# Attention 0 of a two-layer kernel: a pipeline two slots deeper, two banks of turned probabilities, one context bank copied by ScalarE

## The chip, the cores and the metric

The kernel runs on one core of a Trainium2 chip. The core has TensorE (PE, with its weight loads as PEld), VectorE (DVE), ScalarE (ACT), GpSimd (POOL) and SyncE (SP), which issues the DMAs here. Each engine works through its own instructions in order; engines wait for each other through semaphores. TensorE writes only into PSUM, eight banks of 512 fp32 columns. The metric is the device time of one execution in microseconds.

## The reference, cut to what matters

Two layers run one after the other on 1024 tokens of width 256. Each adds attention times a gated feed-forward to the residual. The change is in the attention of layer 0:

```python
q = apply_rope(rmsnorm((x @ Wq + bq) per head, qn_w), pos)          # 16 heads of 128
w = softmax((x @ Wc + bc) in chunks of 16 tokens)                   # 64 compressed entries
entries = sum over a chunk of w * x
ck, cv = apply_rope(rmsnorm(entries @ Wk + bk, kn_w), ends), entries @ Wv + bv
cs = where(block_end <= pos, q @ ck.T * scale, -1e9)
attn = softmax(concat([cs, q @ sink_k * scale]))                    # 64 entries + 1 sink
ctx_c = attn[..., :64] @ cv + attn[..., 64:] * sink_v
lk, lv = apply_rope(rmsnorm(x @ Wlk + blk)), x @ Wlv + blv          # per head
ls = where(0 <= pos_q - pos_k <= 128, q @ lk.T * scale, -1e9)
ctx_l = softmax(ls) @ lv
out = concat over heads(0.5 * (ctx_c + ctx_l)) @ Wo + bo
```

So each query has two softmaxes, one over a local window of at most 129 keys and one over 64 compressed entries and a sink, and the two contexts are averaged.

## The kernel before

The kernel is one program of blocks: layer norm and routing, the 32 experts of layer 0, attention 0 (from about 264 to 722 us of the profile), then layer 1 in one block (its projections, maxima, scores and values, to the end). All instructions are written out by hand, engine by engine, so the order on each engine is the order in the code.

Attention 0 works on units of (head h, tile t of 128 tokens), 16 x 8 = 128 units, one per slot. In slot t of `step(i, p)` each engine does its part of several units, each a fixed number of slots (a lag) behind the projection. `lagged(i, t, lag)` names the unit. The stations of a unit are:

- `project` (L712, TensorE): six matmuls of 384 columns give q, k and v of a tile in one of two banks `B_PJ`. The fp32 product is made of three products of upper and lower parts of weights and input, which is why the weights are split: `upper_weights` (L882, ScalarE), `lower_weights` (L797, VectorE).
- `bias` (L792, VectorE) adds the bias out of PSUM into `RAW`, which holds two heads.
- Twice a head, for four tiles at a time: `square` (L890, ScalarE), `square_sums` (L802 to L808, VectorE), `scale` (L77 to L966, GpSimd: thirteen small steps for the reciprocal root, then the scaling of q and k and the products with the sine), `rope` (L816, L820, VectorE).
- `turn` (L721, TensorE, lag 1): two transposes of q and k; `copy_qk` (L896, ScalarE) takes them to SBUF.
- `scores` (L730 to L734, TensorE, lag 2): the mask through the identity, the local scores of at most 256 columns, the compressed ones of 65, in one of two banks `B_S`.
- `maxima` (L826, L827, VectorE) and `exps` (L904, L906, ScalarE), both in the same slot as the scores. The exponentials go to `PB`, two buffers of 321 columns, with the sums in `LS`.
- `normalise` (L833 to L836, VectorE, lag 3): a reciprocal and two scalings, each with the factor 0.5.
- `turn_p` (L741, L742, TensorE, lag 4): up to three transposes of the probabilities into the one bank `B_PT`; `copy_pt` (L914, L915, ScalarE, same slot, after `exps`) takes them to `PT0`, two buffers.
- `values` (L753, L755, TensorE, lag 5): up to two local products and the compressed one, into one of two banks `B_CTX`, one for each half of a head (four units).
- `copy_ctx` (L841, VectorE, lag 6, every fourth slot) takes a bank to `CTXT`.

Within a slot TensorE does project, turn, scores, turn_p, values. ScalarE does copy_qk, exps, copy_pt and then, in some slots, squares or upper weights. VectorE does normalise, bias, rope (t = 0 and 4), maxima, copy_ctx, sums of squares (t = 4 and 0), lower weights (t = 6). SyncE loads the next head's weights when the lower weights of the head before are made, the bias row once a head's last bias is done, and a sink row.

Unit 0 of a head has no tile to its left, so it has one local part instead of two.

Of the kernel before, what the change touches and what calls it, by code (L numbers as in the profile page):

```python
# [87 lines left out]
def build(nc, din, dout):  # L88
    with ExitStack() as ctx:
# [16 lines left out]
        MASK1 = sb("MASK1", [P, P], BF16)  # L106
        MASKW = sb("MASKW", [P, 512], BF16)
# [17 lines left out]
        CW = sb0("CW", [P, KT, 2 * HD0])  # L125
        CHK = sb0("CHK", [P, P // RB])
        ENT = sb0("ENT", [P, KT, C0])
# [22 lines left out]
        def layer_norm(tag, XN, XNT, with_loads):  # L150
# [5 lines left out]
            with nc.Block() as block:  # L156
                if with_loads:
                    @block.sync
                    def _(sp):
# [4 lines left out]
                        load(sp, MASK1[:].bitcast(U16), din["mask1"])  # L164
                        load(sp, MASKW[:].bitcast(U16), din["mask1w"])
# [266 lines left out]
        sbm = allocator(moe)  # L432
        WGH, WGL = sbm("WGH", [P, 2, KT, QKV], FR), sbm("WGL", [P, 2, KT, QKV], FR)
# [227 lines left out]
        RS = sba("RS", [P, 8, 2])  # L661
        SW = sba("SW", [P, 512])
        PB = sba("PB", [P, 2, WIDTH0])
# [3 lines left out]
        sum_link = sem("sum0_link")  # L667
# [9 lines left out]
        LAG_TURN, LAG_SCORES, LAG_TURN_P, LAG_VALUES = 1, 2, 4, 5  # L677
        B_PJ, B_QK, B_S, B_PT, B_CTX = 0, 2, 3, 5, 6
# [8 lines left out]
        with nc.Block() as block:  # L687
# [17 lines left out]
            def _(pe):  # L705
# [31 lines left out]
                def turn_p(h, t):  # L737
                    pe.wait_ge(p_ready, T * h + t + 1)
                    ge(pe, pt_ready, T * h + t)
                    for a in range(0 if t else 1, 2):  # L740
                        nc.tensor.transpose(PS[:, B_PT, a * P:(a + 1) * P], PB[:, t % 2, a * P:(a + 1) * P], ID[:])  # L741
                    nc.tensor.transpose(PS[0:C0 + 1, B_PT, 2 * P:3 * P], PB[:, t % 2, 2 * P:WIDTH0],  # L742
                                        ID[:]).then_inc(p_turned, 1)

                def values(h, p, t):
# [3 lines left out]
                    if t % 4 == 0:  # L749
                        ge(pe, ctx_copied, 2 * h + t // 4 - 1)  # L750
                    out = PS[:, B_CTX + t // 4, (t % 4) * P:(t % 4 + 1) * P]
# [31 lines left out]
            def _(dve):  # L783
# [39 lines left out]
                def maxima(h, t):  # L823
                    s, u = t % 2, T * h + t
                    dve.wait_ge(scored, u + 1)
                    v.tensor_reduce(MX[:, s, 0:1], PS[:, B_S + s, 0:2 * P], AX, ALU.max, negate=True)  # L826
                    v.tensor_reduce(MX[:, s, 1:2], PS[:, B_S + s, 2 * P:WIDTH0], AX, ALU.max,  # L827
                                    negate=True).then_inc(maxed, 1)

                def normalise(h, t):  # L830
                    s, u = t % 2, T * h + t
                    dve.wait_ge(expd, u + 1)
# [6 lines left out]
                def copy_ctx(h, f):  # L839
                    dve.wait_ge(ctx_done, T * h + 4 * f + 4)  # L840
                    v.tensor_copy(CTXT[:, h, f * 512:(f + 1) * 512], PS[:, B_CTX + f, :]).then_inc(ctx_copied, 1)  # L841
# [24 lines left out]
                lower_weights(0, 0)  # L866
                step(0, 0)
# [10 lines left out]
            def _(act):  # L878
# [21 lines left out]
                def exps(h, t):  # L900
                    s, u = t % 2, T * h + t
                    act.wait_ge(maxed, u + 1)
                    ge(act, p_turned, u - 1)
                    nc.scalar.activation(PB[:, s, 0:2 * P], PS[:, B_S + s, 0:2 * P], ACT.Exp, bias=MX[:, s, 0:1],  # L904
                                         accum_out=LS[:, s, 0:1])
                    nc.scalar.activation(PB[:, s, 2 * P:WIDTH0], PS[:, B_S + s, 2 * P:WIDTH0], ACT.Exp,  # L906
                                         bias=MX[:, s, 1:2], accum_out=LS[:, s, 1:2]).then_inc(expd, 1)

                def copy_pt(h, t):
# [4 lines left out]
                    nc.scalar.activation(PT0[:, s, lo:2 * P], PS[:, B_PT, lo:2 * P], ACT.Copy)  # L914
                    nc.scalar.activation(PT0[0:C0 + 1, s, 2 * P:3 * P], PS[0:C0 + 1, B_PT, 2 * P:3 * P],  # L915
                                         ACT.Copy).then_inc(pt_ready, 1)

                def step(i, p):
                    for t in range(T):
                        h, u = lagged(i, t, LAG_TURN)  # L920
                        if real(h, H0):
                            copy_qk(h, u)
                        h, u = lagged(i, t, LAG_SCORES)
                        if real(h, H0):
                            exps(h, u)
                        h, u = lagged(i, t, LAG_TURN_P)
                        if real(h, H0):
# [983 lines left out]
```

## Time and profile before

| | |
|---|---|
| median of 3 runs | 1505.22 us (1501.69 to 1508.51) |
| profiled execution | 1504.77 us, its span 1503.0 us |
| granted clock of TensorE, mean | 0.977 of full speed |
| busy in the span: TensorE, VectorE, ScalarE, GpSimd | 1376.8, 997.5, 660.2, 466.1 us |

The rows name an engine, a line of the code (L741), an operation, the tile written and the tiles read. A wait is idle time of an engine directly before an instruction, put down to the instruction that released it. Matmuls are pipelined: the duration of one overlaps the next one's, so the time a matmul costs in a dense stream is the distance between starts.

### The profile page before, as it was taken

What the parts mean: (1) busy time and instruction counts of PE and PEld (TensorE: products, weight loads), DVE (VectorE), ACT (ScalarE), POOL (GpSimd) and SP (SyncE); (2) the same over time, 40 slices, a digit from 0 to 9 for tenths busy, and PEclk for the clock granted to TensorE, in tenths of its full rate; (3) what the DMA queues carried; (4) which work ended last, traced back from release to release, by engine and by line L of the source; (5) the groups of instructions that cost most, each with busy time, mean ns of one, the idle gap of its engine ahead of it and who ended that gap; (6) DMA issues with size and microseconds to landing.
All of it is one profiled execution on the core that took longest, in us unless ns stands there. A gap on an engine that the chain in (4) does not pass through costs nothing. (4 is left out here: it accounts for less than half of the span.)

```text
span 1503.0 us, 25721 instructions
## 1 busy us (share of the span) xinstructions
PE 1376.8 (92%) x7171; PEld 1064.0 (71%) x7171; DVE 997.5 (66%) x2481; ACT 660.2 (44%) x1776; POOL 466.1 (31%) x1097
## 2 busy tenths in 40 slices
PE   4789999699999999998997999999999999999999
PEld 4678888688888888887875656565556565656577
DVE  5545554588888888887256586867676767676511
ACT  2223332355555555555003455454546454545520
POOL 2231311355445544553111122223232323231130
PEclk7889999899999999999998999999999999999999
DMA  6634340110010010100100002010101010101000
GB/s 187 159 84 122 96 108 0 32 33 17 16 31 16 16 31 16 31 0 1 45 4 1 17 15 59 16 31 16 31 14 32 8 38 8 32 13 43 23 22 21
DMA packets 48759, 55.84 MB, mean 37 GB/s; under 512 B 17720, under 2 KB 43408, under 8 KB 48688
## 3 DMA queue, kind: packets, MB, share of 16 engines
q1 hardware_dynamic: 48688, 55.04, 13.2%
q8 instruction: 27, 0.44, 0.1%
q14 instruction: 44, 0.36, 0.1%
HBM read 53.45 MB, written 1.31 MB: 36 GB/s over the span
## 5 line engine op out<-in xcount | busy, mean ns | idle before, releaser
L1227 PE MATMUL PS<-PT,V 128*65 128x512 f32 (+3 forms) x768 | 290.0, 486 | 7.2 <-DVE BIG L1496 3.7
L1668 ACT ACTIVATE PT<-PS 128x512 f32<-128x512 f32 (+3 forms) x384 | 185.5, 490 | 250.9 <-PE PS L1194 247.8
L1192 PE MATMUL PS<-QH,KHL 128*128 128x512 f32 (+3 forms) x384 | 198.9, 518 | 0.0
L1799 POOL TENSOR_SCALAR_AFFINE_SELECT PT<-PT 128x128 f32<-128x128 f32 x256 | 88.8, 354 | 350.1 <-ACT PT L1668 349.5
L1446 DVE CUSTOM_DVE_ANT_0 PS<-PS,MASKW 128x128 f32<-128x128 f32 (+3 forms) x256 | 126.0, 496 | 93.2 <-PE PS L1208 74.3
L1227 PEld LDWEIGHTS PS<-PT,V 128*65 128x65 f32 x768 | 98.4, 137 | 94.1 <-issue 45.4
L1208 PE MATMUL PS<-KHL,QH 128*128 128x512 f32 (+3 forms) x384 | 137.9, 360 | 8.4 <-DVE MN L1446 5.3
L904 ACT ACTIVATE PB<-PS,MX 128x256 f32<-128x256 f32 x128 | 60.9, 476 | 183.4 <-DVE MX L827 183.4
L1194 PE MATMUL PS<-QL,KH 65*128 65x512 f32 (+3 forms) x384 | 133.3, 348 | 0.0
L1787 POOL TENSOR_TENSOR TMP<-RAW,T 128x160 f32<-128x160 f32 x128 | 67.6, 550 | 162.7 <-DVE RAW L1462 98.6
L1450 DVE TENSOR_REDUCE MN<-PS 128x1 f32<-128x512 f32 x128 | 87.5, 684 | 30.7 <-PE PS L1208 30.7
L609 DVE TENSOR_TENSOR BIG<-BIG 128x512 f32<-128x512 f32 x48 | 39.3, 818 | 99.5 <-ACT BIG L578 90.4
L712 PE MATMUL PS<-WRH,XH 128*128 128x384 f32 x256 | 98.3, 384 | 5.1 <-DVE WRL L797 4.3
L1240 PE MATMUL PS<-WR,XNT 128*128 128x384 f32 x256 | 97.5, 507 | 4.1 <-DVE RAW L1462 3.9
L1192 PEld LDWEIGHTS PS<-QH,KHL 128*128 128x128 f32 x384 | 72.8, 190 | 37.2 <-issue 18.1
L1194 PEld LDWEIGHTS PS<-QL,KH 65*128 65x128 f32 x384 | 73.0, 190 | 30.2 <-issue 14.3
L1692 ACT ACTIVATE QH<-PS 64x512 fp32r<-64x512 f32 x128 | 75.3, 588 | 33.9 <-PE PS L1263 32.1
L1208 PEld LDWEIGHTS PS<-KHL,QH 128*128 128x128 f32 x384 | 73.5, 192 | 22.9 <-DVE MN L1446 8.9
L578 ACT ACTIVATE BIG<-PS 128x512 f32<-128x512 f32 x48 | 28.7, 598 | 137.9 <-PE PS L545 137.9
L712 PE MATMUL PS<-WRH,XL 128*128 128x384 f32 x256 | 88.0, 344 | 0.0
L712 PE MATMUL PS<-WRL,XH 128*128 128x384 f32 x256 | 87.7, 343 | 0.0
L741 PE MATMUL PS<-ID,PB 128*128 128x128 f32 x240 | 49.8, 284 | 30.5 <-ACT PT L915 28.3
(239 smaller groups left out, 3441.5 us busy)
## 6 DMA issues: line engine op xcount, KB each, us to landing
WR<-in_w SPq DMA_DIRECT2D x24, 384.0 KB, 3.3
ROWS<-reciprocals SPq DMA_DIRECT2D x32, 256.0 KB, 3.5
BIG<-routing_weights SPq DMA_DIRECT2D x16, 384.0 KB, 5.4
BR<-in_b SPq DMA_DIRECT2D x24, 192.0 KB, 3.4
BIG<-routing_weights SPq DMA_DIRECT2D x16, 256.0 KB, 4.9
BIG<-in_gate_t SPq DMA_DIRECT2D x8, 384.0 KB, 5.5
BIG<-in_up_t SPq DMA_DIRECT2D x8, 384.0 KB, 6.0
BIG<-in_down_t SPq DMA_DIRECT2D x8, 384.0 KB, 6.4
```

The source lines that it names most:

```text
L712: ins = nc.tensor.matmul(PS[:, B_PJ + t % 2, 0:QKV], a[:, k, t * P:(t + 1) * P], w[:, p, k, :], start=(k == 0 and x == 0), stop=(k == KT - ...
L1192: nc.tensor.matmul(bank, KHL[:, p, j * P:(j + 1) * P], QH[:, hh, first:first + w], start=True, stop=False)
L1194: ins = nc.tensor.matmul(bank, KH[:, p, j * P:(j + 1) * P], QL[:, hh, first:first + w], start=False, stop=True)
L1208: nc.tensor.matmul(bank, QH[:, hh, t * P:(t + 1) * P], KHL[:, p, first:first + w], start=True, stop=True).then_inc(m_scored, 1)
L1227: ins = nc.tensor.matmul(PS[0:HD1 + 1, B_O, first - half * 512:512], V1[:, p, j, :], PT[:, at:at + w], start=(j == 0), stop=end)
L1240: ins = nc.tensor.matmul(PS[:, bank, 0:QKV], XNT[:, k, t * P:(t + 1) * P], WR1[:, p, k, :], start=(k == 0), stop=(k == KT - 1))
L1446: v.tensor_tensor_reduce(out=bank, in0=bank, in1=MASKW[:, 512 - w:512], scale=-1.0, scalar=-FAR, op0=ALU.add, op1=ALU.min, accum_out=dst). ...
L1450: v.tensor_reduce(dst, bank, AX, ALU.max, negate=True).then_inc(m_reduced, 1)
L1668: nc.scalar.activation(PT[:, at:at + w], PS[:, B_ST + c % 3, 0:w], ACT.Exp).then_inc(expd, 1)
L1692: nc.scalar.activation(QH[rows, slot, b * 512:b * 512 + 512], PS[0:HD1, B_PJ if b else B_T, :], ACT.Copy).then_inc(q_upper, 1)
L1787: ins = g_.tensor_tensor(y[:, :, 32 * b:32 * b + 32], x[:, :, 32 * (1 - b):32 * (1 - b) + 32], S1T[:, t:t + 1, 32 * b:32 * b + 32].to_broa ...
L1799: g_.affine_select(out=x, in_=x, pattern=[[1, P]], compare_op=ALU.is_ge, fill=zero, base=0, channel_multiplier=-1).then_inc(kept, 1)
```

## The change

- The lags become 2 (turn), 3 (scores), 5 (normalise), 6 (turn_p) and 7 (values).
- Turned probabilities get two banks (5 and 6); the context has one bank (7) in place of two, and ScalarE copies it, with the factor 0.5, ahead of everything else in slots 3 and 7. Values of units 0 and 4 wait until the half before is copied.
- `PB` has four buffers of 384 columns, set to zero once by GpSimd. The compressed part is turned and copied with all 128 rows, so one copy does the work of two. One multiplication by a broadcast pair of reciprocals replaces the two scalings.
- On ScalarE the copy of turned probabilities comes before the exponentials. Upper weights move from slot 4 to 2. On VectorE rope comes first in slots 1 and 5, normalise after maxima, lower weights move from slot 6 to 3.
- Two small tensors move into the expert stage's memory, an unused mask and its load go, and the mask of layer 1 is loaded in layer 1's block.

```diff
-        RS = sba("RS", [P, 8, 2])
+        RS = sba("RS", [P, 2, 4])
-        PB = sba("PB", [P, 2, WIDTH0])
+        NPB = 4
+        PB = sba("PB", [P, NPB, 3 * P])
-        LAG_TURN, LAG_SCORES, LAG_TURN_P, LAG_VALUES = 1, 2, 4, 5
-        B_PJ, B_QK, B_S, B_PT, B_CTX = 0, 2, 3, 5, 6
+        LAG_TURN, LAG_SCORES, LAG_NORMALISE, LAG_TURN_P, LAG_VALUES = 2, 3, 5, 6, 7
+        B_PJ, B_QK, B_S, B_PT, B_CTX = 0, 2, 3, 5, 7
...
                 def turn_p(h, t):
                     pe.wait_ge(p_ready, T * h + t + 1)
-                    ge(pe, pt_ready, T * h + t)
-                    for a in range(0 if t else 1, 2):
-                        nc.tensor.transpose(PS[:, B_PT, a * P:(a + 1) * P], PB[:, t % 2, a * P:(a + 1) * P], ID[:])
-                    nc.tensor.transpose(PS[0:C0 + 1, B_PT, 2 * P:3 * P], PB[:, t % 2, 2 * P:WIDTH0],
-                                        ID[:]).then_inc(p_turned, 1)
+                    ge(pe, pt_ready, T * h + t - 1)
+                    for a in range(0 if t else 1, 3):
+                        ins = nc.tensor.transpose(PS[:, B_PT + t % 2, a * P:(a + 1) * P],
+                                                  PB[:, t % NPB, a * P:(a + 1) * P], ID[:])
+                    ins.then_inc(p_turned, 1)
...
                     if t % 4 == 0:
-                        ge(pe, ctx_copied, 2 * h + t // 4 - 1)
-                    out = PS[:, B_CTX + t // 4, (t % 4) * P:(t % 4 + 1) * P]
+                        ge(pe, ctx_copied, 2 * h + t // 4)
+                    out = PS[:, B_CTX, (t % 4) * P:(t % 4 + 1) * P]
...
                 def normalise(h, t):
...
-                    v.reciprocal(RS[:, s, :], LS[:, s, :]).then_inc(recip_link, 1)
+                    v.reciprocal(RS[:, s, :].rearrange("p (a b) -> p a b", a=2),
+                                 LS[:, t % 4, :].unsqueeze(2).to_broadcast([P, 2, 2])).then_inc(recip_link, 1)
                     dve.wait_ge(recip_link, u + 1)
-                    v.tensor_scalar(PB[:, s, 0:2 * P], PB[:, s, 0:2 * P], RS[:, s, 0:1], 0.5, ALU.mult, ALU.mult)
-                    v.tensor_scalar(PB[:, s, 2 * P:WIDTH0], PB[:, s, 2 * P:WIDTH0], RS[:, s, 1:2], 0.5,
-                                    ALU.mult, ALU.mult).then_inc(p_ready, 1)
+                    v.tensor_tensor(x, x, RS[:, s, 0:3].unsqueeze(2).to_broadcast([P, 3, P]),
+                                    ALU.mult).then_inc(p_ready, 1)
...
                 def step(i, p):
                     for t in range(T):
-                        h, u = lagged(i, t, LAG_SCORES + 1)
-                        if real(h, H0):
-                            normalise(h, u)
+                        if t % 4 == 1 and real(i - 1, H0):
+                            rope(i - 1, 1 - p, t // 4)
                         if real(i, H0):
                             bias(i, p, t)
-                        if t == 0 and real(i - 1, H0):
-                            rope(i - 1, 1 - p, 0)
-                        if t == 4 and real(i - 1, H0):
-                            rope(i - 1, 1 - p, 1)
                         h, u = lagged(i, t, LAG_SCORES)
                         if real(h, H0):
                             maxima(h, u)
-                        h, u = lagged(i, t, LAG_VALUES + 1)
-                        if u % 4 == 3 and real(h, H0):
-                            copy_ctx(h, u // 4)
+                        h, u = lagged(i, t, LAG_NORMALISE)
+                        if real(h, H0):
+                            normalise(h, u)
                         if t == 4 and real(i, H0):
                             square_sums(i, p, 0)
-                        if t == 6 and real(i + 1, H0):
+                        if t == 3 and real(i + 1, H0):
                             lower_weights(i + 1, 1 - p)
...
+                dve.wait_ge(pb_set, 1)
...
                     act.wait_ge(maxed, u + 1)
-                    ge(act, p_turned, u - 1)
+                    ge(act, p_turned, u + 1 - NPB)
...
                     lo = 0 if t else P
-                    nc.scalar.activation(PT0[:, s, lo:2 * P], PS[:, B_PT, lo:2 * P], ACT.Copy)
-                    nc.scalar.activation(PT0[0:C0 + 1, s, 2 * P:3 * P], PS[0:C0 + 1, B_PT, 2 * P:3 * P],
-                                         ACT.Copy).then_inc(pt_ready, 1)
+                    nc.scalar.activation(PT0[:, s, lo:3 * P], PS[:, B_PT + s, lo:3 * P], ACT.Copy).then_inc(pt_ready, 1)
+
+                def copy_ctx(h, f):
+                    act.wait_ge(ctx_done, T * h + 4 * f + 4)
+                    nc.scalar.activation(CTXT[:, bass.ds(h, 1), f * 512:(f + 1) * 512],
+                                         PS[:, B_CTX, :].unsqueeze(1), ACT.Copy, scale=0.5).then_inc(ctx_copied, 1)
 
                 def step(i, p):
                     for t in range(T):
+                        h, u = lagged(i, t, LAG_VALUES + 1)
+                        if u % 4 == 3 and real(h, H0):
+                            copy_ctx(h, u // 4)
                         h, u = lagged(i, t, LAG_TURN)
                         if real(h, H0):
                             copy_qk(h, u)
+                        h, u = lagged(i, t, LAG_TURN_P)
+                        if real(h, H0):
+                            copy_pt(h, u)
                         h, u = lagged(i, t, LAG_SCORES)
                         if real(h, H0):
                             exps(h, u)
-                        h, u = lagged(i, t, LAG_TURN_P)
-                        if real(h, H0):
-                            copy_pt(h, u)
                         if t == 3 and real(i, H0):
                             square(i, p, 0)
-                        if t == 4 and real(i + 1, H0):
+                        if t == 2 and real(i + 1, H0):
                             upper_weights(i + 1, 1 - p)
...
+                g.memset(PB[:], 0.0).then_inc(pb_set, 1)
...
-                        load(sp, MASK1[:].bitcast(U16), din["mask1"])
-                        load(sp, MASKW[:].bitcast(U16), din["mask1w"])
...
+                sp.dma_start(MASKW[:].bitcast(U16), din["mask1w"]).then_inc(mask1_loaded, 16)
...
+                    dve.wait_ge(mask1_loaded, 16)
```

## Rows read from the trace of the kernel before

**Rows 1.** Busy us (instructions) by engine in a stretch; last: granted clock, DMA share, GB/s.
```profile
354.40:627.40 273.00, 249.84 (x1730) 231.13 (x1730) 232.18 (x610) 153.98 (x612) 136.69 (x390) 1.00 0.08 22
```
**Rows 2.** Copies of upper weights: the third by time (start, length), then all sixteen.
```profile
299.48 0.84 ACT L882 ACTIVATE WRH<-WR 128x768 fp32r<-128x768 f32 x1
...
L882 ACT ACTIVATE WRH<-WR x16: 829/844/849, 264.0 to 654.6; 128x768 fp32r<-128x768 f32 x16
```
**Rows 3.** Timeline of TensorE (start, length): first projections of three slots.
```profile
454.88 0.42 PE L712 MATMUL PS<-WRH,XH 128*128 128x384 f32 x1
...
457.89 0.42 PE L712 MATMUL PS<-WRH,XH 128*128 128x384 f32 x1
...
460.81 0.42 PE L712 MATMUL PS<-WRH,XH 128*128 128x384 f32 x1
```
**Rows 4.** Waits from 354.4 to 627.4: us in total, times, longest.
```profile
PE PS L741 <- ACT PT L915: 16.3, 35, 0.7
PE PS L721 <- DVE ROT L820: 4.7, 15, 0.4
```
**Rows 5.** Timeline of all engines around the slot at 460.81; idle time before in brackets.
```profile
459.77 0.55 DVE L792 TENSOR_TENSOR RAW<-PS,BR 128x384 f32<-128x384 f32 x1
...
460.23 1.22 DVE L816 TENSOR_TENSOR ROT<-RAW,TAB 128x1024 f32<-128x1024 f32 x1
...
462.09 0.42 DVE L826 TENSOR_REDUCE MX<-PS 128x1 f32<-128x256 f32 x1
...
462.56 1.21 DVE L802 TENSOR_REDUCE NRM<-TMP 128x8 f32<-128x1024 f32 x1
...
462.67 0.47 ACT L904 ACTIVATE PB<-PS,MX 128x256 f32<-128x256 f32 x1 [1.83 <-DVE MX L827]
...
463.43 0.27 ACT L914 ACTIVATE PT<-PS 128x128 f32<-128x128 f32 x1
...
464.00 0.41 PE L741 MATMUL PS<-ID,PB 128*128 128x128 f32 x2 [0.59 <-ACT PT L915]
...
464.09 0.16 DVE L833 RECIPROCAL RS<-LS 128x2 f32<-128x2 f32 x1
...
464.72 0.55 DVE L792 TENSOR_TENSOR RAW<-PS,BR 128x384 f32<-128x384 f32 x1
```
**Rows 6.** Timeline: the last projection and the last copy of a context bank.
```profile
687.20 0.34 PE L712 MATMUL PS<-WRH,XL 128*128 128x384 f32 x1
...
720.87 0.69 DVE L841 COPY BIG<-PS 128x512 f32<-128x512 f32 x1 [3.19 <-PE PS L755]
```
**Rows 7.** Groups by line, 354.4 to 627.4: busy us, mean ns, idle before.
```profile
L792 DVE TENSOR_TENSOR RAW<-PS,BR 128x384 f32<-128x384 f32 x80 | 43.9, 548 | 0.0
L835 DVE TENSOR_SCALAR PB<-PB,RS 128x256 f32<-128x256 f32 x80 | 36.6, 457 | 2.8
L836 DVE TENSOR_SCALAR PB<-PB,RS 128x65 f32<-128x65 f32 x80 | 25.4, 317 | 0.0
L797 DVE TENSOR_TENSOR WRL<-WR,WRH 128x768 fp32r<-128x768 f32 x10 | 15.5, 1548 | 0.0
```
**Rows 8.** Timelines of GpSimd and VectorE at the start of attention 0.
```profile
275.44 0.20 POOL L77 TENSOR_TENSOR NRM<-NRM,NC 128x8 f32<-128x8 f32 x1 [11.23 <-DVE NRM L808]
...
276.20 0.95 DVE L797 TENSOR_TENSOR WRL<-WR,WRH 128x768 fp32r<-128x768 f32 x1
...
276.29 0.93 POOL L81 TENSOR_TENSOR NRM<-NRM,NC 128x8 f32<-128x8 f32 x1
...
283.65 1.23 DVE L816 TENSOR_TENSOR ROT<-RAW,TAB 128x1024 f32<-128x1024 f32 x1 [4.46 <-POOL SW L966]
```
**Rows 9.** Timeline of TensorE at the start: two turns of queries, idle time before.
```profile
285.66 0.69 PE L721 MATMUL PS<-ID,ROT 128*128 128x128 f32 x2 [6.08 <-DVE ROT L820]
...
297.96 0.44 PE L721 MATMUL PS<-ID,ROT 128*128 128x128 f32 x2 [2.76 <-DVE ROT L820]
```
**Rows 10.** DMA of the bias row (L474): us from issue to landing.
```profile
DMA to landing us min/median/max: 3.1/3.2/6.3
```

More of the change, by code:

```diff
@@ L105, in build @@
         IDB = sb("IDB", [P, P], BF16)
-        MASK1 = sb("MASK1", [P, P], BF16)
-        MASKW = sb("MASKW", [P, 512], BF16)
         BOB = sb("BOB", [P, D])
@@ L432, in build @@
         sbm = allocator(moe)
+        CW = sbm("CW", [P, KT, 2 * HD0])
+        ENT = sbm("ENT", [P, KT, C0])
         WGH, WGL = sbm("WGH", [P, 2, KT, QKV], FR), sbm("WGL", [P, 2, KT, QKV], FR)
@@ L666, in build @@
         squared, summed, nrm_link, swapped = sem("squared0"), sem("summed0"), sem("norm0_link"), sem("swapped0")
-        sum_link = sem("sum0_link")
+        sum_link, pb_set = sem("sum0_link"), sem("pb0_set")
         rope_link, roped, turned, qkt_ready = sem("rope0_link"), sem("roped0"), sem("turned0"), sem("qkt_ready0")
@@ L823, in maxima @@
                 def maxima(h, t):
-                    s, u = t % 2, T * h + t
+                    s, u, b = t % 4, T * h + t, B_S + t % 2
                     dve.wait_ge(scored, u + 1)
-                    v.tensor_reduce(MX[:, s, 0:1], PS[:, B_S + s, 0:2 * P], AX, ALU.max, negate=True)
-                    v.tensor_reduce(MX[:, s, 1:2], PS[:, B_S + s, 2 * P:WIDTH0], AX, ALU.max,
+                    v.tensor_reduce(MX[:, s, 0:1], PS[:, b, 0:2 * P], AX, ALU.max, negate=True)
+                    v.tensor_reduce(MX[:, s, 1:2], PS[:, b, 2 * P:WIDTH0], AX, ALU.max,
                                     negate=True).then_inc(maxed, 1)
@@ L831, in normalise @@
                     s, u = t % 2, T * h + t
+                    x = PB[:, t % NPB, :].rearrange("p (a n) -> p a n", a=3)
                     dve.wait_ge(expd, u + 1)
-                    v.reciprocal(RS[:, s, :], LS[:, s, :]).then_inc(recip_link, 1)
+                    v.reciprocal(RS[:, s, :].rearrange("p (a b) -> p a b", a=2),
+                                 LS[:, t % 4, :].unsqueeze(2).to_broadcast([P, 2, 2])).then_inc(recip_link, 1)
                     dve.wait_ge(recip_link, u + 1)
-                    v.tensor_scalar(PB[:, s, 0:2 * P], PB[:, s, 0:2 * P], RS[:, s, 0:1], 0.5, ALU.mult, ALU.mult)
-                    v.tensor_scalar(PB[:, s, 2 * P:WIDTH0], PB[:, s, 2 * P:WIDTH0], RS[:, s, 1:2], 0.5,
-                                    ALU.mult, ALU.mult).then_inc(p_ready, 1)
-                def copy_ctx(h, f):
-                    dve.wait_ge(ctx_done, T * h + 4 * f + 4)
-                    v.tensor_copy(CTXT[:, h, f * 512:(f + 1) * 512], PS[:, B_CTX + f, :]).then_inc(ctx_copied, 1)
+                    v.tensor_tensor(x, x, RS[:, s, 0:3].unsqueeze(2).to_broadcast([P, 3, P]),
+                                    ALU.mult).then_inc(p_ready, 1)
                 def step(i, p):
                     for t in range(T):
-                        h, u = lagged(i, t, LAG_SCORES + 1)
-                        if real(h, H0):
-                            normalise(h, u)
+                        if t % 4 == 1 and real(i - 1, H0):
+                            rope(i - 1, 1 - p, t // 4)
                         if real(i, H0):
                             bias(i, p, t)
-                        if t == 0 and real(i - 1, H0):
-                            rope(i - 1, 1 - p, 0)
-                        if t == 4 and real(i - 1, H0):
-                            rope(i - 1, 1 - p, 1)
                         h, u = lagged(i, t, LAG_SCORES)
@@ L900, in exps @@
                 def exps(h, t):
-                    s, u = t % 2, T * h + t
+                    s, u, b = t % 4, T * h + t, B_S + t % 2
+                    x = PB[:, t % NPB, :]
                     act.wait_ge(maxed, u + 1)
-                    ge(act, p_turned, u - 1)
-                    nc.scalar.activation(PB[:, s, 0:2 * P], PS[:, B_S + s, 0:2 * P], ACT.Exp, bias=MX[:, s, 0:1],
+                    ge(act, p_turned, u + 1 - NPB)
+                    nc.scalar.activation(x[:, 0:2 * P], PS[:, b, 0:2 * P], ACT.Exp, bias=MX[:, s, 0:1],
                                          accum_out=LS[:, s, 0:1])
-                    nc.scalar.activation(PB[:, s, 2 * P:WIDTH0], PS[:, B_S + s, 2 * P:WIDTH0], ACT.Exp,
+                    nc.scalar.activation(x[:, 2 * P:WIDTH0], PS[:, b, 2 * P:WIDTH0], ACT.Exp,
                                          bias=MX[:, s, 1:2], accum_out=LS[:, s, 1:2]).then_inc(expd, 1)
@@ L1021, in build @@
         KC = sb1("KC", [P, HPG])
+        MASKW = sb1("MASKW", [P, 512], BF16)
         WO1A = sb1("WO1A", [P, NPAIR // 2, D])
@@ L1065, in build @@
         summed_o, used_o, link_o, x_new = sem("out0_summed"), sem("out0_used"), sem("out0_link"), sem("out0_x_new")
-        bo1_loaded, f1_loaded = sem("bo1_loaded"), sem("f1_loaded")
+        bo1_loaded, f1_loaded, mask1_loaded = sem("bo1_loaded"), sem("f1_loaded"), sem("mask1_loaded")
         out_summed, out_gated, out_link, out_based, out_ready, out_stored = (
@@ L1887, in layouts @@
     out["mask0"] = bf16_bits(mask0.reshape(P, T * WIDTH0))
-    out["mask1"] = bf16_bits(np.where(k <= r, np.float32(0), far))
-    out["mask1w"] = np.concatenate([np.zeros((P, 512 - P), np.uint16), out["mask1"]], 1)
+    out["mask1w"] = np.concatenate([np.zeros((P, 512 - P), np.uint16), bf16_bits(np.where(k <= r, np.float32(0), far))], 1)
     out["cos0"], out["sin0"] = rope_tables(np.arange(S), ROPE0 // 2, HD0 - ROPE0, ROPE0)
```

2 lines of the change are left out of this document (removed).

## Prediction

> **What bounds the kernel now.** I read the busy time by stage first. In ten heads in the middle of attention 0, TensorE is busy 249.8 of 273.0 us at the full granted clock, VectorE 232.2, ScalarE 154.0, GpSimd 136.7 [rows 1]. So TensorE leads, but VectorE, at 23.2 us a head, is close behind, and TensorE's busy time overstates its need, since matmuls overlap. The period of a head comes from the copies of the upper weights, one a head: from 299.48 to 654.6 us there are 13 heads, 27.3 us each [rows 2].
>
> What TensorE needs without a wait is read from start to start of its slots. Between the first projections at 454.88 and 457.89 nothing waits: 3.01 us is a full slot. The next, to 460.81, lacks one 128-column pass and takes 2.92 [rows 3], so a pass is about 0.1. Unit 0 of a head has no left neighbour and lacks five passes (one transpose, two for a value product, two for half a score product). A head without waits is 8 x 3.01 - 0.5 = 23.6 us; 3.7 us a head are lost to waits.
>
> The list of waits says where: 16.3 us over the ten heads before the transposes of probabilities (L741), on ScalarE's copy of the previous ones (L915), and 4.7 us before the transposes of queries (L721), on the rope [rows 4]. They look smaller than 37 us since each also costs the overlap with the matmul before it. The slot at 460.81 shows the chain: VectorE does the rope at 460.23, so the maxima start only at 462.09; ScalarE, in order, starts the exponentials at 462.67 and only then the copy (463.43); TensorE, with one bank for turned probabilities, waits until 464.00 [rows 5]. The copy's own input had long been there. The bound is an order: rope, maxima, exponentials, copy, next transpose, inside a slot.
>
> **The change, part by part.**
> *Lags, buffers, order on ScalarE.* The second bank lets a transpose wait for the copy of two units before, and the copy goes ahead of the exponentials. Queries are turned two slots behind, with the rope one slot earlier than its turn. Probabilities are normalised two slots after their exponentials. Each link that closed within a slot gets one slot more, so the 3.7 us a head can go, if nothing else is late.
>
> *VectorE.* The copies of the context bank leave it (two a head, 0.69 us each by the last one [rows 6]). Two scalings, 457 + 317 ns, become one multiplication of 384 columns. The nearest row of a tensor_tensor with 384 columns is the bias add, 548 ns [rows 7]; it reads PSUM, the new one only SBUF. Lower end: 0.55. Upper end: the subtraction of weights, two SBUF inputs too, took 0.95 us with little on GpSimd [rows 8] and 1548 ns on average in the stage [rows 7]; 0.55 x 1.63 = 0.90. I take 0.65: GpSimd's wide work covers about a third of a head. VectorE then needs 23.2 - 1.4 - 8 x 0.12 = 20.8 us a head (20.0 to 22.8), below TensorE's 23.6.
>
> *ScalarE.* Two copies of a context half come to it; per slot two copies (to 65 and to 256 columns) become one. At 154.0 / 10 = 15.4 us a head the sum has room either way. But it is in order, and there is now one context bank: the values of units 0 and 4 wait until the previous half is copied, and that copy heads ScalarE's slots 3 and 7, with the query copy, the probability copy and the exponentials queued behind it. I walk VectorE from slot 0, by the starts in rows 5: maxima 0.47, rope 1.86, bias 0.46, sums of squares 1.53, normalise 0.63. Scores are done 2.3 us into slot 0 (an estimate: the projections, two transposes and the scores come first); 2.3 + 0.47 + 0.63 + 1.53 (sums) + 1.86 (rope) + 0.46 + 0.47 + 0.63 (slot 1) + 0.46 + 0.47 (slot 2) = 8.8, with start-up and release between engines about 9.4, 0.4 us into slot 3. Behind it ScalarE does 0.76 of exponentials (462.67 to 463.43 [rows 5]), 0.84 of upper weights [rows 2] and the copy, 0.69 by VectorE's row: 2.7. TensorE wants the bank at 2.15. I charge 0.6 us a head (0 to 0.6 taken as the bounds). In slot 7 the same walk ends before the values. A head comes to 24.2 us, 3.1 less; 14 heads give 43.
>
> *Transposes.* The third has 128 stationary columns instead of 65. The same 128 columns stream; only the weight load, beside the matmul before it, is longer. Between nothing and one pass (0.1 x 112 slots = 11 us); I take nothing.
>
> *Start.* TensorE waited 6.08 us for the first rope and 2.76 for the second [rows 9]. The sums for the second half now come ahead of that rope on VectorE, so GpSimd can go straight on and the 2.76 goes; a projection (over a third of a slot) fits into the first wait, and the slots after lose some of the steady waits. I take 6 us (3 to 8). The memset of the probability buffers on GpSimd, for which VectorE waits, lies in 11.23 us in which GpSimd has nothing [rows 8]; with TensorE two projections ahead it costs nothing up to some 4 us, then one for one, once.
>
> *End.* From the last projection (687.20) to the last copy (720.87) are 34 us [rows 6]. Two more slots stand there, but of transposes and values alone, and the waits of those slots shrink: 3 us gained, between 6 gained and 4 lost.
>
> *Weights and loads.* On ScalarE and VectorE the split of weights moves to slots 2 and 3, ahead of the squares on ScalarE. SyncE still issues the bias row only after a head's last bias; it lands in 3.1 to 6.3 us [rows 10], and two slots plus the place at the end of slot 2 give about 8. The weights before it and the sink row behind it have more. Two loads fewer in the first block and one more at the start of attention 1, whose reader comes after all of a group's projections: nothing, within 1 us either way.
>
> **Sum.** 43 + 6 + 3 = 52 us. The profiled execution took 1504.77 us (span 1503.0, 1.8 around it), 0.45 under the median of the runs, 1505.22. Forecast 1504.8 - 52 = 1452 us.
>
> **The rivals.**
> *GpSimd's chain becomes late.* From its first step at 275.44 to the rope that waited for it at 283.65 are 8.2 us, and in it a step of 8 columns took 0.93 us while a two-input subtraction ran on VectorE at 276.20 [rows 8]. In the new order the rope of the other half (1.9 us) and some four normalisations (0.55 to 0.90) fall into it: about 7.5 + 1.9 + 2 to 3 = 11.4 to 12.4 us, where four slots leave about 11.6. For it: the 0.93. Against: not each of the thirteen steps meets one. Late by 1 us, twice a head, with the bias queued behind the rope: 28 us back, 1480. The Trainium skill, SBUF — State Buffer, Who interferes with whom, states the mechanism as an exclusive lock between a two-input operation on VectorE and reads of GpSimd, where the loser stands still. The 0.93 us agrees.
> *VectorE stays a bound.* At its upper end it needs 22.8 of 23.6; of the 4.1 us a head in which it is not busy now, half stays. 22.8 + 2.1 = 24.9 a head, 0.7 more than I charge, and with the slots that then miss their bias perhaps twice that: 1462 to 1472.
> *Nothing moves.* If the wait only changes its name, because slots 0 and 1 load VectorE by 3 to 4 us and everything is queued on that, the head stays near 27: 1500 to 1508. The two slots of slack between exponentials and use speak against it.
> *Slower.* The single context bank. Each lateness of ScalarE now stops TensorE at units 0 and 4, and the copy holds all that is queued behind it. If that closes a loop (values late, copy late, exponentials late, maxima late), both waits grow. From 1.9 us each (52 / 28) the gain is gone; at 2.4 each 1452 + 28 x 2.4 = 1519 us. Against it: the walk gives 0.6 and 0.
>
> **How the numbers follow.** Forecast (1440 to 1460): 0.60. VectorE bound (to 1472): 0.15. GpSimd late (1480): 0.12. More than forecast, under 1440: 0.05. No change: 0.04. Slower: 0.04. Range: the forecast with no charge for the bank (8 us) and the best ends of start and end (4 us) gives 1440 below; above, 1476, inside the GpSimd case, leaves out about 0.17. 0.5% (7.5 us) is about what a measurement can tell from no change; faster by more: 0.92.
>
> **What would show it.** Right: the copies of upper weights 24.0 to 24.4 us apart; no wait of L741's successor on the copy of probabilities; a wait of values on the new copy in ScalarE, once a head, near 0.6 us; the merged multiplication at 0.55 to 0.75 us. Wrong: a head at 25 us or more; VectorE waiting for GpSimd before the rope; waits of a projection for the bias; waits of values above 1 us.

## The result, and the profile after

The changed kernel takes 1531.13 us (median of 4 runs, 1529.82 to 1533.96) against 1505.22 for the kernel before: ratio 1.0175, 95% interval 1.0141 to 1.0210, slower by some 26 us. The 1505.22 is the median of three runs; a fourth, in a slower state, took 1597.61 us and is left out. Forecast were 1452 us. The profiled execution took 1530.16 us, its span is 1528.1 (before: 1503.0).

The same stretch of attention 0 as in [rows 1], busy us by engine, after:

```profile
354.40:627.40 273.00, 234.54 (x1578) 213.07 (x1577) 193.82 (x468) 148.30 (x502) 155.46 (x356) 1.00 0.07 20
```

In equal time the trace has 1578 matmuls of TensorE where it had 1730, and VectorE, which was to become lighter, is now idle for 79 us instead of 41. The clock is at full speed in both. The copies of upper weights, as in [rows 2], after:

```profile
L872 ACT ACTIVATE WRH<-WR x16: 836/840/848, 261.6 to 670.8; 128x768 fp32r<-128x768 f32 x16
```

The fourth of them starts at 311.1, the sixteenth at 670.8: 12 heads of 30.0 us, where a head took 27.3. The list of waits for the stretch of [rows 4], after (total, times, longest):

```profile
DVE RAW L789 <- PE PS L752: 75.9, 46, 2.7
PE PS L718 <- DVE ROT L817: 20.9, 18, 1.2
...
PEld PS L738 <- DVE PB L834: 15.9, 37, 0.6
...
PE PS L738 <- DVE PB L834: 10.6, 36, 0.4
PE PS L750 <- ACT BIG L909: 6.8, 9, 0.8
```

The first row is new; before, the bias (L792, now L789) waited for no values. It waits now for the last matmul of the values (L752), 8 us a head, in five of a head's eight slots. The wait on ScalarE's copy of probabilities, 16.3 us before, is gone, as intended; in its place TensorE waits for VectorE, for the rope and for the normalisation (L834). Two slots in the middle, from 453.84 and from 458.85, show how, after (start, length, idle before):

```profile
451.11 0.56 DVE L789 TENSOR_TENSOR RAW<-PS,BR 128x384 f32<-128x384 f32 x1 [2.62 <-PE PS L752]
...
452.73 1.21 DVE L799 TENSOR_REDUCE NRM<-TMP 128x8 f32<-128x1024 f32 x1
...
453.84 0.43 PE L709 MATMUL PS<-WRH,XH 128*128 128x384 f32 x1
...
456.27 0.44 PE L718 MATMUL PS<-ID,ROT 128*128 128x128 f32 x2 [1.13 <-DVE ROT L817]
...
457.88 0.55 PE L738 MATMUL PS<-ID,PB 128*128 128x128 f32 x3 [0.43 <-DVE PB L834]
...
458.71 0.39 PE L752 MATMUL PS<-PT,CV 65*128 65x128 f32 x2
...
458.85 0.42 PE L709 MATMUL PS<-WRH,XH 128*128 128x384 f32 x1
...
459.22 0.56 DVE L789 TENSOR_TENSOR RAW<-PS,BR 128x384 f32<-128x384 f32 x1 [1.40 <-PE PS L752]
...
460.36 0.74 DVE L834 TENSOR_TENSOR PB<-PB,RS 128x384 f32<-128x384 f32 x1
...
461.16 0.55 PE L738 MATMUL PS<-ID,PB 128*128 128x128 f32 x3 [0.25 <-DVE PB L834]
...
462.50 0.68 PE L750 MATMUL PS<-PT,RAW 128*128 128x128 f32 x4 [0.80 <-ACT BIG L909]
...
463.17 0.42 PE L709 MATMUL PS<-WRH,XH 128*128 128x384 f32 x1
...
463.54 0.56 DVE L789 TENSOR_TENSOR RAW<-PS,BR 128x384 f32<-128x384 f32 x1 [2.44 <-PE PS L752]
```

Read the second slot as a ring. The values end (459.10), which lets the bias start (459.22); maxima and normalisation stand behind the bias on VectorE; the transposes (461.16) need the normalisation; the next values stand behind the transposes on TensorE, and in this slot wait another 0.80 us for ScalarE's copy of the context bank (462.50); and only then may the next bias start (463.54). From projection to projection 4.32 us pass instead of 3.01.

In the slot before, which takes 5.01 us, more stands behind the bias (451.11): maxima, normalisation, the sums of squares (452.73) and the rope, for which the turn of the queries waits until 456.27; the normalisation is late too (457.88). The ring does not close everywhere. By the starts of projections, slots 2, 3 and 6 of a head take about 5.0, 4.3 and 4.9 us, slot 7 3.4 to 3.5, and the other four 3.0 to 3.2. The rope stands in VectorE's slots 1 and 5, right ahead of the turns of slots 2 and 6.

Why the bias waits is in a line that the diff does not touch. `RAW` holds the projected tiles of two heads, 16 tiles, and the values read them. Before the bias of (i, t) overwrites the tile of (i-2, t), the values of unit (i-2, t+1), the last reader, must be done: `ge(dve, ctx_done, T * (h - 2) + min(t + 2, T))`. `lagged` counts a lag from the head before, so a `LAG_VALUES` of 7 puts the values 8 + 7 = 15 slots behind their projection: unit (i-2, t+1) has its values in slot t of step i, as the last work of the very slot whose projection the bias is to take (in slot 7 one slot before). At 5 they were done two slots earlier.

The stage's own arithmetic closes: from the first projection (263.5) to the last (713.6) 450.1 us, before 265.9 to 687.2, 421.3: 28.8 more. The third head's first projection starts at 297.80, before at 308.09. So the first two heads, which overwrite nothing, gained 7.8 us, and the 14 others lost 36.7, 2.6 each. The span grew by 25.1: of the 28.8, a first projection that came earlier takes back 2.5, the stage's end 0.5 and the other stages the rest.

### The profile page after: what moved, and what is told of

Same layout as the page of the kernel before. It is cut to its first block and busy times, and to the rows that moved or that the text cites. A ratio compares the mean times of both kernels' runs of the same rounds, so it can differ in the third digit from the quotient of the medians.

```text
span 1528.1 us, 25494 instructions
## 1 busy us (share of the span) xinstructions
PE 1382.5 (90%) x7171; PEld 1063.4 (70%) x7171; DVE 970.1 (63%) x2321; ACT 674.1 (44%) x1680; POOL 520.5 (34%) x1098
## 5 line engine op out<-in xcount | busy, mean ns | idle before, releaser
L789 DVE TENSOR_TENSOR RAW<-PS,BR 128x384 f32<-128x384 f32 x128 | 70.8, 554 | 121.8 <-PE PS L752 114.0
L605 DVE TENSOR_TENSOR BIG<-BIG 128x512 f32<-128x512 f32 x48 | 42.5, 885 | 97.3 <-ACT BIG L574 88.3
L77 POOL TENSOR_TENSOR NRM<-NRM,NC 128x8 f32<-128x8 f32 x32 | 33.9, 1060 | 161.9 <-DVE NRM L805 161.9
L718 PE MATMUL PS<-ID,ROT 128*128 128x128 f32 x256 | 51.0, 281 | 41.2 <-DVE ROT L817 41.0
```

The source lines that it names most:

```text
L789: v.tensor_tensor(RAW[:, p, t, :], PS[:, B_PJ + t % 2, 0:QKV], BR[:, p, :], ALU.add).then_inc(biased, 1)
```

## Experiments

A head's time in the table is read like the 30.0 above, from the copies of upper weights. Medians are of 4 runs, of 2 for "no wait of the bias" and of 10 for "the same, no wait of the bias" and "maxima, bias, normalise". The three kernels without the bias's wait leave out the use of the projected values in the local context; they show what the wait costs and could not be used.

| kernel | median us | before | ratio (95%) | head, us |
|---|---|---|---|---|
| after | 1531.13 | 1505.22 | 1.0175 (1.0141 to 1.0210) | 30.0 |
| no wait of the bias | 1459.70 | 1505.48 | 0.9699 (0.9676 to 0.9721) | 24.7 |
| lags one less | 1476.24 | 1505.48 | 0.9801 (0.9781 to 0.9821) | 25.7 |
| bias last | 1465.46 | 1505.48 | 0.9744 (0.9722 to 0.9767) | 25.0 |
| kernel before, two slots deeper | 1604.38 | 1505.48 | 1.0677 (1.0645 to 1.0710) | 34.1 |
| the same, no wait of the bias | 1507.84 | 1506.35 | 1.0016 (1.0003 to 1.0028) | 27.3 |
| normalise, maxima, bias | 1465.83 | 1505.84 | 0.9743 (0.9722 to 0.9764) | 25.2 |
| maxima, bias, normalise | 1502.01 | 1506.35 | 0.9976 (0.9964 to 0.9988) | 27.7 |
| lags one less, bias last | 1476.38 | 1505.84 | 0.9813 (0.9792 to 0.9835) | 25.7 |
| bias last, one bank of turned probabilities | 1466.51 | 1505.84 | 0.9740 (0.9718 to 0.9763) | 25.0 |
| bias last, exponentials first | 1473.06 | 1505.84 | 0.9791 (0.9768 to 0.9814) | 25.5 |
| bias last, two scalings | 1461.28 | 1506.35 | 0.9714 (0.9692 to 0.9737) | 24.8 |
| no wait of the bias, two scalings | 1456.17 | 1504.08 | 0.9680 (0.9664 to 0.9696) | 24.5 |

My theory was the ring above. Its rivals were causes that the prediction had feared: the single context bank, the normalisation's new form with the load of VectorE, and GpSimd's chain.

**No wait of the bias** (after, with one operand of the values and one wait changed):

```diff
-                        nc.tensor.matmul(out, RAW[:, p, t - 1 + a, 2 * HD0:3 * HD0], PT0[...],
+                        nc.tensor.matmul(out, WO0[:, t - 1 + a, 0:HD0], PT0[...],
...
-                    ge(dve, ctx_done, T * (h - 2) + min(t + 2, T))
```

> The changed kernel, with the local values read from a fixed weight tile (the output weights of this layer) in place of the projected values, so that nothing of RAW is read late, and with the bias's wait for the values of the head before last taken out. Everything else stands. The kernel therefore leaves out the use of the projected values. Theory 1 (the bias waits for the values of its own slot, since RAW holds two heads and the values now come 15 slots after the projection): the waits of the bias on L752 go, a head falls from 30.0 us to 24 to 25, the time to 1445 to 1470 us. Theory 2 (GpSimd is held up by VectorE's two-input work, the rope comes late): the wait of the bias goes but the rope stays late, a head stays above 27 us, 1495 us or more. Theory 3 (the single context bank): the wait of values on the copy grows, a head above 27 us.

Measured: 1459.70 us, 24.7 us a head. Its waits between 354 and 660 us:

```profile
PEld PS L738 <- DVE PB L833: 10.4, 24, 0.5
PE PS L738 <- DVE PB L833: 7.1, 24, 0.4
...
PE PS L718 <- DVE ROT L816: 1.5, 1, 1.5
...
PE PS L750 <- ACT BIG L908: 0.2, 1, 0.2
```

One wait carries the whole loss and all but 8 us of the missing gain: all other parts of the change stand as they were, and the kernel is 3% faster than before. The waits on the context bank (0.2) and on the rope (once) are all but gone with it, so they were followers and not causes.

**Lags one less** (normalise 4, turn_p 5, values 6):

```diff
-        ... LAG_NORMALISE, LAG_TURN_P, LAG_VALUES = 2, 3, 5, 6, 7
+        ... LAG_NORMALISE, LAG_TURN_P, LAG_VALUES = 2, 3, 4, 5, 6
```

> The changed kernel with lags 2, 3, 4, 5, 6 in place of 2, 3, 5, 6, 7: normalise, turn_p and values one slot earlier, all else as changed. Theory 1: the values that the bias waits for are those of the slot before, so the wait is over when its projection ends; a head 24 to 25.5 us, 1450 to 1475 us. Theory 2 (rope late through GpSimd): a head stays at 27 us or more, 1495 us or more. Theory 3 (context bank): the relation of values and copy is the same, 1495 us or more.

Measured: 1476.24 us. With the values one slot earlier the bias waits for no values any more. The change pays with less depth.

**Bias last** (the depth kept, the wait moved behind what must not stand behind it):

```diff
-                        if real(i, H0):
-                            bias(i, p, t)
                         h, u = lagged(i, t, LAG_SCORES)
...
                             normalise(h, u)
+                        if real(i, H0):
+                            bias(i, p, t)
```

> The changed kernel with the bias moved behind maxima and normalise in VectorE's slot; lags and waits stand. Theory 1: the wait for the values of the slot is over, or nearly, when VectorE comes to it, and nothing queued behind it but the rope of the next slot; a head 24.5 to 26.5 us, 1455 to 1490 us. Theory 2 or 3: 29 us a head or more, 1515 us or more.

Measured: 1465.46 us. Now the bias still needs the values of its slot, but what TensorE needs of VectorE in that time is already done. Its list of waits, 354 to 660 us, has no bias on values, and on TensorE:

```profile
PE PS L718 <- DVE ROT L817: 7.4, 18, 1.0
...
PE PS L738 <- DVE PB L834: 0.2, 1, 0.2
```

The normalisation is late once; what is left is the rope, for which a turn waits 18 times in some 12 heads. Slots 2 and 6 take 3.6 and 3.7 us, the other six 2.8 to 3.0.

**The kernel before, two slots deeper** (depth alone, none of the other edits):

```diff
-        LAG_TURN, LAG_SCORES, LAG_TURN_P, LAG_VALUES = 1, 2, 4, 5
+        LAG_TURN, LAG_SCORES, LAG_TURN_P, LAG_VALUES = 3, 4, 6, 7
```

> The kernel before with all its lags two larger (3, 4, 6, 7 for turn, scores, turn_p, values, normalise 5), nothing else: two context banks, one bank of turned probabilities, the old orders. Theory 1: the depth alone makes the bias wait for its slot's values, and slows the kernel before by 2 us a head or more: 1530 to 1590 us. Theories 2 and 3 (the new orders and the single bank cost the time): 1500 to 1512 us.

Measured: 1604.38 us, 34.1 us a head. Waits, 354 to 660 us:

```profile
PE PS L741 <- ACT PT L915: 69.7, 57, 2.6
DVE RAW L792 <- PE PS L755: 50.9, 59, 1.7
```

The same ring is longer here: behind the bias stand the rope (in two slots of a head), maxima, exponentials, the copy of probabilities on ScalarE and the next transposes. With the other parts of the change the ring has fewer links, and a head takes 30.0 us.

**The same without the bias's wait** (the two edits of the first experiment):

> The kernel before with lags two larger, the local values read from a fixed weight tile instead of the projected values, and the bias's wait for the values taken out, so the use of the projected values is left out. If the whole loss of the deeper kernel before (1604 us) is the bias's wait: 1500 to 1515 us, that is the kernel before and two slots of filling. If depth costs by another way too (weights, sinks, end of the pipeline): 1530 us or more.

Measured: 1507.84 us, 27.3 us a head, the old time (ratio 1.0016). So of the loss of 99 us by depth this wait is all but 1.5, and depth by itself gains nothing either. The old bound, the order of exponentials and copy within a slot, stays at this depth: the transposes' wait for the copy is 34.2 us there between 354 and 660, and was 18.5 in the kernel before.

**Which of the works behind the bias matters.** Normalise first, then maxima, then bias:

> The changed kernel with VectorE's slot in the order rope, normalise, maxima, bias. Normalise needs the exponentials of two slots before, so it fills the time in which VectorE waits for scores in the run with the bias last. Theory 1 (the order on VectorE around the bias's wait is all that is lost): a head falls below the 25.0 us of that run, to 24.0 to 24.8, 1448 to 1462 us. If TensorE's own work or ScalarE is next: no change from 1465 us within 4.

Measured: 1465.83 us, the same as with the bias last; the better time that I expected of it did not come. Between 354 and 660 us the bias still waits 22.0 us for values (28 times) in this order, and the kernel is no slower for it. TensorE's wait for the rope falls from 7.4 us to 1.0, but that of the values for ScalarE's copy of the context rises from 0.2 to 6.0. Maxima, then bias, then normalise:

> The changed kernel with the bias between maxima and normalise. The maxima no longer stand behind the wait for the values, normalise does, with two slots of slack. If the maxima behind the wait were the loss: as with the bias last, 1460 to 1470 us. If normalise behind the wait is late for its transpose: 1475 us or more.

Measured: 1502.01 us, 27.7 us a head. Waits, 354 to 660 us:

```profile
DVE RAW L789 <- PE PS L752: 34.5, 42, 0.9
PEld PS L738 <- DVE PB L834: 18.8, 44, 0.6
PE PS L718 <- DVE ROT L817: 17.4, 22, 0.8
...
PE PS L738 <- DVE PB L834: 11.2, 33, 0.4
```

Moving only the maxima ahead gives 2.3 of the 5 us a head back. The normalisation behind the wait keeps the ring closed, since the very next slot's transposes need it. With both ahead of the wait the 5 us come back; the normalisation alone ahead of it was not run.

**Lags one less and bias last:**

> Lags 2, 3, 4, 5, 6 and the bias behind normalise. With the bias last its wait for values is over already at lag 7, so the shallower pipeline should bring nothing: normalise now needs the exponentials of the slot before, which VectorE asks for earlier than they are ready. Theory 1: 1462 to 1485 us, not faster than bias last alone (1465). If the wait for values still costs there: below 1460.

Measured: 1476.38 us, as with lags one less (1476.24). Where the wait does not bind, its place does not matter, which speaks against the bias last being simply the better order. It also prices the seventh slot: with the bias last, lag 7 is 11 us faster than lag 6. What makes lag 6 slower was not tried further; its slots 2 and 6 take 4.0 and 3.9 us where lag 7 has 3.6 and 3.7.

**What the parts of the change bring, once the bias is last.** One bank of turned probabilities and two of context again, all else kept (the bank numbers in the writes and copies, which follow, are not shown):

```diff
...
-                    ge(pe, pt_ready, T * h + t - 1)
+                    ge(pe, pt_ready, T * h + t)
...
-                        ge(pe, ctx_copied, 2 * h + t // 4)
-                    out = PS[:, B_CTX, (t % 4) * P:(t % 4 + 1) * P]
+                        ge(pe, ctx_copied, 2 * h + t // 4 - 1)
+                    out = PS[:, B_CTX + t // 4, (t % 4) * P:(t % 4 + 1) * P]
...
```

> The run with the bias last, with one bank of turned probabilities and two context banks (ScalarE still copies the context). If the second bank of turned probabilities is what pays: back toward 27 us a head, 1485 us or more. If the order on ScalarE (copy before exponentials) already frees the one bank in time: 1460 to 1470 us, and if the single context bank cost TensorE something, the lower end of it.

Measured: 1466.51 us against 1465.46: nothing. The second bank of turned probabilities and the single context bank together make no difference that these runs can tell; they were not tried one by one. The exponentials before the copy of probabilities again:

```diff
+                        h, u = lagged(i, t, LAG_SCORES)
+                        if real(h, H0):
+                            exps(h, u)
                         h, u = lagged(i, t, LAG_TURN_P)
                         if real(h, H0):
                             copy_pt(h, u)
-                        h, u = lagged(i, t, LAG_SCORES)
-                        if real(h, H0):
-                            exps(h, u)
```

> The run with the bias last, with ScalarE's old order: exponentials ahead of the copy of turned probabilities. With two banks the copy has a whole slot before the values need it. If that slack is enough: 1460 to 1472 us. If the copy behind the exponentials still stops TensorE, now before the values: 1480 us or more.

Measured: 1473.06 us: the order on ScalarE is worth about 8 us (0.5 us a head), with two banks. The two scalings in place of the one multiplication:

```diff
-                    v.tensor_tensor(x, x, RS[:, s, 0:3].unsqueeze(2).to_broadcast([P, 3, P]),
-                                    ALU.mult).then_inc(p_ready, 1)
+                    y = PB[:, t % NPB, :]
+                    v.tensor_scalar(y[:, 0:2 * P], y[:, 0:2 * P], RS[:, s, 0:1], 1.0, ALU.mult, ALU.mult)
+                    v.tensor_scalar(y[:, 2 * P:WIDTH0], y[:, 2 * P:WIDTH0], RS[:, s, 2:3], 1.0,
+                                    ALU.mult, ALU.mult).then_inc(p_ready, 1)
```

> The run with the bias last, with the two scalings of the kernel before (256 and 65 columns) in place of the one multiplication of 384; ScalarE keeps the factor 0.5. The prediction put the pair 0.12 us a slot above the one (0.77 to 0.65). If VectorE has room: 1463 to 1470 us. If VectorE sets the pace: 1475 us or more.

Measured: 1461.28 us, 4 us better than with the multiplication: the best kernel that computes the whole, 70 us ahead of the change as it was made and 45 ahead of the kernel before. Finally both, no wait of the bias and two scalings:

> The values are read from the resident output weights instead of the projected values, so the bias waits for no values (the use of the projected values is left out of the result), and the two scalings of the kernel before stand in place of the merged multiplication. It asks what of the distance between the forecast (24.2 us a head, 1452 us) and the kernel without the bias's wait (24.7 us, 1459.7) is the merged multiplication. Theory (the multiplication is it: the transposes of probabilities still waited for it by 10.4 and 7.1 us in 305 us there, and taking it out was worth 4 us with the bias last): the head comes to 24.2 to 24.4 us, those waits nearly go, 1452 to 1457 us. Rival (TensorE's own dense slot is longer than the 3.01 us read off two starts): the head stays at 24.6 to 24.8 us, 1458 to 1462 us, with hardly a wait left in front of TensorE.

Measured: 1456.17 us, 24.5 us a head: the time is in the first theory's range, the head between the two, and the waits fell only from 10.4 and 7.1 us to 8.7 and 5.2. Four starts of slots with what lies in the second of them, and then the waits left, 354 to 660 us:

```profile
486.76 0.42 PE L709 MATMUL PS<-WRH,XH 128*128 128x384 f32 x1
...
489.77 0.42 PE L709 MATMUL PS<-WRH,XH 128*128 128x384 f32 x1
...
489.94 0.69 DVE L816 TENSOR_TENSOR ROT<-ROT,SW 128x512 f32<-128x512 f32 x1
...
491.95 0.25 DVE L835 TENSOR_SCALAR PB<-PB,RS 128x65 f32<-128x65 f32 x1
...
492.25 0.44 PE L738 MATMUL PS<-ID,PB 128*128 128x128 f32 x2 [0.22 <-DVE PB L835]
...
493.12 0.42 PE L709 MATMUL PS<-WRH,XH 128*128 128x384 f32 x1
...
495.92 0.43 PE L709 MATMUL PS<-WRH,XH 128*128 128x384 f32 x1
```

```profile
PEld PS L738 <- DVE PB L835: 8.7, 25, 0.4
...
PE PS L738 <- DVE PB L835: 5.2, 24, 0.2
```

A slot without a wait takes 3.01 us, as read off before, and the one of unit 0's values 2.80. Two slots a head (3.35 at 489.77, 3.45 at 501.95) are longer: VectorE has the rope first (to 490.6), the scalings end at 492.20, and the transposes wait for them. The multiplication thus was about a third of the 0.5 us a head that were missing (24.7 to 24.2). But 24.2 held 0.6 for the context bank, which costs nothing here; over the dense 23.6 the head has 0.9 too much, nearly all of it in these two slots. By this trace that is the rope's place ahead of the normalisation, which no run tried otherwise.

## Why the prediction was wrong

**The step that failed** is "Each link that closed within a slot gets one slot more, so the 3.7 us a head can go, if nothing else is late." The links that I followed are the ones the diff edits: buffers of probabilities, banks, the query's turn. A longer lag also lengthens the life of each buffer that it spans, and `RAW`, with its unchanged 16 tiles, had two slots of slack in the kernel before and none at 15 slots of lag. The front of this document says that `RAW` holds two heads, and the walk of VectorE in the prediction has the bias at 0.46 us from start to start, without a wait; the line with `T * (h - 2)` was not set against the new lags. So the sum put at nothing a wait that the trace after has at 75.9 us in nine heads, 8 us a head. The trace of before could not show it, since a wait that never binds leaves no row.

**The rivals** missed it too. The one on the other side was the single context bank, at 1519 us: the sign and nearly the size of what happened, by another mechanism. In the changed kernel that bank's wait is 6.8 us in 273, 0.7 us a head, but it goes to 0.2 us in all when the bias's wait goes, and two context banks, tried with the bias last, gain nothing. Of what would show it, "Wrong: a head at 25 us or more" came true.

**What held.** The dense slot, 3.01 us. The order named as the bound, in part: put back, with two banks, the exponentials before the copy cost 8 us, where the change was to gain 52, and the wait L741 on L915 is gone. The start: without the bias's wait and with two scalings, the first projection to the last is 376.0 us (265.2 to 641.2), 45.3 less than before; 7.8 of it lie ahead of the third head, where I took 6. GpSimd's chain was no bound: from 454.43 to 463.78 it took 9.35 us, and 9.0 and 9.7 in the last experiment (from 464.30 and 476.47), where the rival feared 11.4 to 12.4.

**What was off in size.** The bank's 0.6 us a head is nothing with the bias last or without its wait (0.2 us in 305). Its working is off as well: the terms listed for the walk add up to 9.3 us, not 8.8, so by them the charge would have been 1.0 and the forecast some 1458 us. The end gained 0.5 us in the changed kernel (713.57 to 746.79, against 33.67 in [rows 6]) and 2.0 in the last experiment, not 3. And the merged multiplication was to save VectorE 0.12 us each. VectorE on the last steps of a normalisation, bias last with the multiplication, first beside GpSimd's wide products, then beside one of its small steps:

```profile
459.78 2.04 POOL L956 TENSOR_TENSOR RAW<-RAW,NRM 128x512 f32<-128x512 f32 x2
...
460.99 1.24 DVE L834 TENSOR_TENSOR PB<-PB,RS 128x384 f32<-128x384 f32 x1
...
462.15 0.55 DVE L789 TENSOR_TENSOR RAW<-PS,BR 128x384 f32<-128x384 f32 x1
...
494.41 0.56 DVE L834 TENSOR_TENSOR PB<-PB,RS 128x384 f32<-128x384 f32 x1
494.88 0.55 DVE L789 TENSOR_TENSOR RAW<-PS,BR 128x384 f32<-128x384 f32 x1
```

And with the two scalings:

```profile
461.48 0.61 DVE L835 TENSOR_SCALAR PB<-PB,RS 128x256 f32<-128x256 f32 x1
462.01 0.53 DVE L836 TENSOR_SCALAR PB<-PB,RS 128x65 f32<-128x65 f32 x1
...
462.45 0.54 DVE L789 TENSOR_TENSOR RAW<-PS,BR 128x384 f32<-128x384 f32 x1
...
494.47 0.35 DVE L835 TENSOR_SCALAR PB<-PB,RS 128x256 f32<-128x256 f32 x1
494.74 0.25 DVE L836 TENSOR_SCALAR PB<-PB,RS 128x65 f32<-128x65 f32 x1
494.90 0.55 DVE L789 TENSOR_TENSOR RAW<-PS,BR 128x384 f32<-128x384 f32 x1
```

From start to the bias's start the multiplication takes 0.47 beside a small step and 1.16 beside the wide products; the two scalings take 0.43 and 0.97. The prediction added the durations of two scalings, 457 + 317 ns, though recorded durations on VectorE overlap (494.47 and 0.35 end behind 494.74), so the sum overstated what they cost. Its 0.65 us for the multiplication was right as a duration, as the group in the changed kernel shows (354.4 to 627.4: busy us, mean ns, idle before), and the saving was still a loss:

```profile
L834 DVE TENSOR_TENSOR PB<-PB,RS 128x384 f32<-128x384 f32 x73 | 47.5, 650 | 2.5
```

Without the wait on `RAW` the change as made takes 1459.70 us, 8 above the forecast and inside its range; the wait that I did not look for is worth the other 71. That this comes so near is partly luck: the 0.6 us a head charged for the bank is not there, and the head is 1.1 over the dense 23.6 by waits, mostly on the normalisation, that the sum had at nothing.

## What to carry to other kernels

When a pipeline is made deeper, write down for every buffer the slots from its first write to its last read beside the slots until it is written again, the buffers that the diff leaves alone first of all; a wait that has slack leaves no row in the trace, so the list of waits cannot warn. If slots and buffer come out equal, the wait can still be cheap when it stands last in its engine's slot: here that order alone was worth 66 us, more than one slot less of lag (55), and far more than a bank (nothing) or the choice between one multiplication and two scalings (4). Compare costs on one engine by distances between starts, not by sums of durations.

## What the runs showed of the hardware

GpSimd stands still for whole instructions beside some of VectorE's. The kernel after, at the start of a rope:

```profile
454.26 1.23 DVE L813 TENSOR_TENSOR ROT<-RAW,TAB 128x1024 f32<-128x1024 f32 x1
...
454.43 1.12 POOL L77 TENSOR_TENSOR NRM<-NRM,NC 128x8 f32<-128x8 f32 x1 [4.79 <-DVE NRM L805]
...
455.52 0.69 DVE L817 TENSOR_TENSOR ROT<-ROT,SW 128x512 f32<-128x512 f32 x1
455.63 0.64 POOL L79 TENSOR_TENSOR NRM<-NRM 128x8 f32<-128x8 f32 x1
456.13 0.55 DVE L789 TENSOR_TENSOR RAW<-PS,BR 128x384 f32<-128x384 f32 x1
...
456.35 0.20 POOL L80 TENSOR_TENSOR NRM<-NRM 128x8 f32<-128x8 f32 x1
```

A step of 8 columns ends within 0.1 us of the rope's instruction that it started behind, 1.12 and 0.64 us instead of 0.20, while beside the bias, which has one input in PSUM, the next step takes its 0.20. The Trainium skill, SBUF — State Buffer, Who interferes with whom, says that VectorE with two inputs in SBUF contends with reads of GpSimd and with at most one does not, outside its two-port modes; the trace agrees on both. These two steps cost the chain about 1.4 us of the 9.35, and the rope behind it did not wait.
